# Which loads of an eight-core decoder kernel are issued at the start, and which behind the first tokens

**Profile.** One profiled execution on the slowest core, in us unless ns is written; L12 is line 12 of the kernel. 1 busy time (PEld: TensorE's weight loads), 2 busy tenths in 40 slices (PEclk: granted clock), 3 DMA queues, 4 the chain that ended last, 5 costly groups with the idle time before them and its releaser, 6 DMA issues.

```text
span 297.1 us, 5916 instructions; the slowest of 8 cores (291.7 to 297.1 us)
## 1 busy us (share of the span) xinstructions
PE 278.5 (94%) x1967; PEld 224.9 (76%) x1967; DVE 236.2 (80%) x922; ACT 195.1 (66%) x652; POOL 91.4 (31%) x132
## 2 busy tenths in 40 slices
PE   7498979899999999999999999999999999989993
PEld 4354545556998898999999999899989987556541
DVE  5657599997787889878967999876555599999776
ACT  2157999768898897658803310575698897767662
POOL 1333513537402112017732230303013514112263
PEclk9779999999999999999999999999999999999998
DMA  3998000000000000000000000000000000000001
GB/s 67 258 282 300 3 0 2 0 1 4 0 2 0 1 3 0 2 1 2 0 2 0 3 0 2 0 3 0 1 2 0 3 0 2 1 2 0 1 18 53
DMA packets 4085, 7.61 MB, mean 26 GB/s; under 512 B 463, under 2 KB 2827, under 8 KB 3928
## 3 DMA queue, kind: packets, MB, share of 16 engines
q1 hardware_dynamic: 3480, 6.15, 6.9%
q10 hardware_dynamic: 576, 1.10, 1.4%
HBM read 6.72 MB, written 0.52 MB: 24 GB/s over the span
## 4 chain that ended last, share of the span: by engine, by line
PE 73%; DVE 12%; ACT 9%; DMA 3%; issue 1%; POOL 1%; DVEq 0%; ACTq 0%
PE PM L646 10%; PE PM L607 5%; PE PM L608 5%; PE PM L609 5%; PE PM L684 5%; PE PM L580 4%; PE PM L704 4%; PE PM L854 3%; PE PM L577 3%; PE PM L461 3%; PE PM L696 2%; DMA early<-in_early_dram 2%; ACT b_p L923 2%; DVE x_sum L1657 2%; DVE xc L1696 1%; ACT b_p L931 1%
## 5 line engine op out<-in xcount | busy, mean ns | idle before, releaser
L646 PE MATMUL PM<-wdn,m_h 128*128 128x128 f32 x256 | 31.2, 275 | 0.0
L646 PEld LDWEIGHTS PM<-wdn,m_h 128*128 128x128 f32 x256 | 29.9, 192 | 0.0
L1055 ACT ACTIVATE b_p<-PM,b_nm 128x128 f32<-128x128 f32 x64 | 22.7, 376 | 5.8 <-DVE b_nm L1560 5.6
L1033 ACT ACTIVATE m_h<-PM 128x512 f32<-128x512 f32 x32 | 17.9, 599 | 13.0 <-PE PM L609 12.7
L1248 POOL TENSOR_TENSOR m_h<-m_h 128x512 f32<-128x512 f32 x16 | 17.3, 1104 | 21.6 <-ACT m_h L1033 21.6
L1533 DVE SCALAR_TENSOR_TENSOR xc<-PM,m_w,xc 128x128 f32<-128x128 f32 x56 | 18.4, 346 | 3.9 <-PE PM L646 3.1
L580 PEld LDWEIGHTS PM<-m_h 77*128 77x128 f32 x144 | 20.1, 191 | 1.4
L1261 POOL TENSOR_TENSOR b_p<-b_p,b_rs 128x512 f32<-128x512 f32 x8 | 8.7, 1098 | 39.2 <-DVE b_rs L1569 39.2
L1046 ACT ACTIVATE m_h<-PM 128x512 f32<-128x512 f32 x16 | 9.6, 601 | 16.4 <-PE PM L609 16.4
L580 PE MATMUL PM<-m_h 77*128 77x128 f32 x144 | 20.3, 274 | 0.0
L1235 POOL TENSOR_TENSOR s_rs<-s_ve,mhalf 128x2 f32<-128x2 f32 x12 | 8.7, 724 | 34.8 <-DVE s_ve L1454 34.8
(11 more groups left out here) (308 smaller groups left out, 876.2 us busy)
## 6 DMA issues: line engine op xcount, KB each, us to landing
staging<-in_L_ffn_w_up_dram SPq DMA_DIRECT2D x2, 512.0 KB
wdn<-in_L_ffn_w_down_dram SPq DMA_DIRECT2D x1, 1024.0 KB
m_h<-in_x_dram SPq DMA_DIRECT2D x4, 128.0 KB, 5.8
staging<-in_L_attn_Wq_dram SPq DMA_DIRECT2D x1, 512.0 KB
wo<-in_L_attn_Wo_dram SPq DMA_DIRECT2D x1, 512.0 KB
fw<-in_L_ffn_expert_w_dram SPq DMA_DIRECT2D x1, 512.0 KB
out_dram<-xc SPq DMA_DIRECT2D x4, 128.0 KB, 1.8
b_p<-in_fused_dram ACTq DMA_DIRECT2D x1, 448.0 KB, 7.4
```

Source lines behind the costliest of these rows:

```text
L646: last = mm(ch.PB[:, f, (e % 4) * 128:(e % 4) * 128 + 128], ch.m_h[:, 2 * e + k, b * T:b * T + T], wdn[:, 2 * e + k, :], start=(k == 0), s ...
L1033: f(ch.m_hj[:, j, :], ch.PB[:, j % 2, :], ACT.Relu).then_inc(B["relu_r"].sem, 1)
L1055: last = f(ch.b_p[:, j, :], ch.PB[:, h, i * T:i * T + T], ACT.Exp, bias=ch.b_nm[:, j:j + 1], accum_out=ch.b_sum[:, j:j + 1])
```

**Timings so far.**

- time, three runs: 299.12, 297.46 and 333.18 us, median 299.12
- profiled execution: 298.87 us; span of its slowest core 297.1 us; cores 291.7 to 297.1 us
- busy: PE, DVE, ACT, POOL: 278.5 us (94%), 236.2 (80%), 195.1 (66%), 91.4 (31%)
- chain that ended last: PE 73%, DVE 12%, ACT 9%, DMA 3%
- x tokens: 4 issues of 128 KB: 5.8 us from issue to landing (median)
- early weights: 160.0 and 206.5 KB: 6.1 us (second part) and 3.5 us (first part) from issue to landing
- fused weights, 448 KB: issued at 4.48 us, landing 7.4 us later
- gru weights, 256 KB: issued at 4.96 us, landing 8.9 us later

**Task.**

```python
def reference(x, ctx, ...):
    x = x + L0_attn(layernorm(x))             # 8 heads; out1 - lam * out2, lam from the lambdas; layernorm; @ Wo
    x = x + L0_xattn(layernorm(x), ctx)       # 3 iterations: softmax over slots, GRU
    x = x + L0_moe(layernorm(x))              # 8 experts, top 2, squared relu
    x = x + L1_attn(layernorm(x))             # 8 heads of 128, causal
    x = x + L1_xattn(layernorm(x), ctx)       # 16 heads, keys taken at strides 1, 2, 4, 8
    return x + L1_ffn(layernorm(x))           # 8 experts, thresholded gate
```

**Change tried.** SyncE issues the tokens of chains a, b and c at the start, and those of d behind the wait for a's; before, b, c and d stood behind the wait. ScalarE issues the second part of the early weights at once behind the first; before, it stood behind the wait for a's tokens. Context, fused, gru and late weights stay behind that wait. The lists of the engines are as they were.

```diff
--- before.py
+++ after.py
@@ -396,10 +396,10 @@
                 sp.dma_start(ch.cin[:], a["ctx_tok"][:, k * GB:k * GB + GB, :]).then_inc(ch.ctx_loaded, 16)
                 sp.dma_start(ch.cT[:], a["ctx_feat"][:, k * GB:k * GB + GB, :]).then_inc(ch.ctx_loaded, 16)
 
-            load_tokens(0)
+            for k in range(3):
+                load_tokens(k)
             sp.wait_ge(chains[0].x_loaded, 16)
-            for k in range(1, NCH):
-                load_tokens(k)
+            load_tokens(3)
             for k in range(NCH):
                 load_context(k)
             for place, weight in late_loads:
@@ -891,10 +891,10 @@
             f = nc.scalar.activation
 
             act.dma_start(early[:, 0:N_FIRST], a["early"][:, 0:N_FIRST]).then_inc(early_loaded, 16)
+            act.dma_start(early[:, N_FIRST:], a["early"][:, N_FIRST:]).then_inc(values_loaded, 16)
             act.wait_ge(set_vec, 1)
             f(warm[:], mhalf[:, 0:1], ACT.Exp)
             act.wait_ge(chains[0].x_loaded, 16)
-            act.dma_start(early[:, N_FIRST:], a["early"][:, N_FIRST:]).then_inc(values_loaded, 16)
             act.dma_start(fused[:, 0:sum(FUSED.values())], a["fused"]).then_inc(fused_loaded, 16)
             act.dma_start(gru[:], a["gru"]).then_inc(fused_loaded, 16)
```

**Outcome.** New time over old: 0.9911, so faster.

The changed kernel takes 295.57 us (median of 5 runs, 295.24 to 295.69), the kernel before 298.42 us (median of 5). The ratio is 0.9911, with a 95% interval of 0.9883 to 0.9940: 2.7 us faster, with an interval of 1.8 to 3.5 us. That is clear of noise and under 2%. The profiled execution took 295.24 us; its slowest core, core 6, spans 293.4 us.

A forecast was written before the change was run, and what follows sets the result against it. The head was taken as bound by loads, not yet TensorE. From 298.5 us: 3.5 us gained at the first maxima, less 0.4 for later first tokens, plus 0.3 for the clock, leaves 3.4: 295.1 us, range 292.3 to 298.0.

The forecast's parts named there:

- the cause of the wait: Head: b's tokens and the second early weights leave only after a's tokens land; VectorE stands 2.67 us at b's tokens.
- two of the named terms: Head: 0.4 us lost to later first tokens where not hidden, some 0.3 us gained from less matmul time at low clock.
- the gate that the sum was built on: VectorE's norm-bias product L1762, before a's first maxima, needs gru, landing near 12.5 to 13; maxima near 14.2 instead of 17.70.
- the first step of the argument: Head: b's tokens and second early weights both wait for a's tokens; VectorE, in program order, reaches the lambdas after 9.31 us.
- the first tokens: Start of head: a's tokens and first early part land 0.3 to 0.5 us later as some 0.75 MB shares the queues.
- the clock: TensorE in the head, at 0.65 and 0.82 granted clock: some 0.3 us gained from less matmul time at low clock.
- the forecast's 3.5 us: a's first maxima on VectorE start near 14.2 us instead of 17.70, because gru lands sooner: 3.5 us gained.
- The losing case: Head: five transfers at once delay a's tokens and identity over 1 us, gru no sooner, clock falls later; 299.5 us.
- The carry to the end: Behind the head TensorE is 94% busy with no DMA on the chain, so the 3.4 us shift should carry through.

**Why the prediction came out.**

The forecast was 295.1 us in a range of 292.3 to 298.0; measured were 295.57 us, or 2.7 us saved where 3.4 were expected. The direction, the cause of the wait and the size hold. But two of the named terms were wrong in size and largely cancelled, and the gate that the sum was built on did not close, so that the number came this close is in part luck.

**Main cause.** VectorE runs in order and came to b's tokens and then to the second part of the early weights, and both had been issued only when a's tokens had landed. With both at the start, b's statistics follow 2.4 us behind a's on all eight cores, and no core has TensorE idle for more than about 0.4 us before b's transpose; before, four of eight had 1.8 to 3.8 us, and behind that stop their granted clock fell to 0.50 for some microseconds. Either load alone at the start gave nothing: 298.97 us for the tokens and 299.14 us for the weights, beside 298.98 us. This was forecast, as both stood in the first step of the argument. With b's tokens and the weights at the start, but c's tokens behind a's, the kernel took 296.20 us, as good as the whole change (ratio 0.9918 beside 0.9911).

**Mis-sized: the first tokens.** The forecast let a's tokens land 0.3 to 0.5 us later. On the slowest core they took 5.63 us instead of 3.32, 2.3 us more. Over the eight cores a's statistics started 0.5 us later in the mean, so the term was right for a typical core. But the time is set by the worst of eight, and there it was off by almost 2 us in this execution. That is one draw: two other kernels with the same loads at the start (and VectorE held by memsets) had a's statistics at 4.56 and 4.83 us at worst, and with one of the two loads alone at the start it was 5.82 and 5.92 us (5.03 us before the change). The Trainium skill says, on the page "DMA: Bandwidth & Descriptors", section "Latency and other measured facts", that HBM latency rises under high load, from 0.2 to 2 us. The spread here, 3.3 to 5.6 us for a wait on the same 128 KB, is of that order; no run here isolates its cause.

**Mis-sized: the clock.** The forecast named 0.3 us for the matmuls at the low clock. On the slowest cores of the two profiles the stretch from TensorE's transpose of b's normed tokens to a's first maxima (VectorE's reduction L1400 over a's first scores) went from 5.33 to 3.46 us, 1.9 us, and the stretch from there to the third maxima (the third run of L1400) gave 0.7 us more. With VectorE held about 3 us by memsets ahead of b's statistics, 5 idle products (matmuls whose output is not used) that kept TensorE busy took 1.8 us off the mean core (297.6 to 295.8 us). The term was mis-sized because it took the mean clock of a stretch (0.65) as a small tax. TensorE's work in that stretch lies on the path one piece behind another, so half the clock nearly doubles it: the four score products (L461) that the first maxima wait for took 2.08 us on the slowest core before and 1.13 us after. The granted clock in the microseconds behind the gap reads 0.50, 1.2 GHz, and otherwise 1.00, 2.4 GHz. The Trainium skill has the same two states on the page "TensorE: Matmul & The Clock Gate", section "What's actually happening", and on the same page, section "HAM oscillation — how this bites in real kernels", tells of a matmul kernel that falls to half rate at each wait for a load. The trace of the kernel before agrees, with one such fall on each of the four cores that stood for 1.8 us or more.

**Wrong gate.** The forecast built its sum on a gate. It said that the norm-bias product (L1762), which stands ahead of a's maxima on VectorE and needs the fused and gru loads, would hold a's maxima at about 14.2 us. They started at 14.82 us on the slowest core, close to that, but not for that reason: gru had landed at 12.4 us (issued at 6.79, 5.6 us), and L1762 ran at 13.21 without a wait. Only one of eight cores waited for gru, 0.32 us. L1762 had waited for nothing before the change either: its row, 14.22 us on the slowest core, has no idle time before it. What sets the maxima on the slowest core now is the landing of a's tokens and, behind it, a run of dependent work 8.3 us long (6.47 to 14.82; 5.56 to 13.90 on core 0). The forecast also put gru at 12.5 to 13 us and the maxima at 14.2, which leaves 1.2 to 1.7 us between them, where 3.5 us stood (14.22 to 17.70), and gave no reason for the difference. Measured are 1.6 us (13.21 to 14.82), and the difference is TensorE's clock. So most of the clock's price was in the forecast's 3.5 us unnamed, which is why the sum came out although its clock term did not.

**The losing case** (contention delays a's tokens by over 1 us, gru lands no sooner, and the clock falls later): its first part came true on two cores of eight (a's statistics at 5.56 and 6.47 us, beside 4.13). gru landed at 12.4 us on the slowest core, where it had landed at 13.9, and the clock fell on none in the head. A delay of a's tokens moves the whole head, but it opens no gap between a and b, where the clock was lost.

**The carry to the end** held: 3.6 us gained by the third maxima, 3.7 us in the slowest core's span, 3.6 us between the two profiled executions. The medians have 2.9 us, the ratio 2.7. That the rest of the program neither adds to a gain nor takes from it is seen in the traces of all eight kernels that were run: on 46 of their 64 cores it takes 274.4 to 274.8 us from the third maxima to the end, however late these were. On the other 18 the clock falls once more behind the head, and it takes 275.7 to 276.7 us.

**What to carry to other kernels.**

When an in-order engine stands at one load, look which loads the next instructions need and move them together: the one on the chain of waits is only the last of several, and moved alone it may give nothing. Price a stop of TensorE twice, as the wait and as the dependent matmuls behind it, which ran at half the clock here, and read both from a core that stopped and one that did not. Before naming an instruction as the gate, look whether its row shows idle time. With eight cores look at all of them: a change that only removes the bad cases leaves the best core where it was and still moves the time.

**What the hardware showed that was not expected.**

- A stop of TensorE is not always followed by the low clock. With the tokens alone at the start one core idled 2.0 us and kept 1.00, with the second part alone one idled 1.9 us and kept it; one that idled 1.8 us before the change fell to 0.50 for about 3 us. All 18 cores that idled 2.3 us or more before b's transpose fell, in the kernels without added idle products.
- The first idle products, which every kernel here issues from 1.3 us on, run at half the rate of the later ones although the granted clock is recorded as 1.00 from the start. Weight loads of the idle products start 0.64 us apart, and on core 1 after the change they are 0.3 us apart from 5.3 us on. On core 2 they keep 0.64 us up to 6.6 us. There the idle products end late and a's first transpose, ready at the same time, starts at 7.53 instead of 6.72 us. The two rows, core 1 and then core 2, of TensorE:

```profile
1.32 5.56 PE L419 MATMUL PM<-wvi 128*128 128x384 f32 x10 [1.32 <-DVE wvi L1331]
6.72 0.38 PE L432 MATMUL PM<-early,xn 128*128 128x128 f32 x2
```

```profile
1.32 6.37 PE L419 MATMUL PM<-wvi 128*128 128x384 f32 x10 [1.32 <-DVE wvi L1331]
7.53 0.38 PE L432 MATMUL PM<-early,xn 128*128 128x128 f32 x2
```

- The clock also falls once far behind the head, on some cores and not on others: on 14 cores between 265 and 280 us (two before the change, three after) and on four between 30 and 50 us. In the run with delay and idle products the cores with it were 0.8 to 2.0 us longer (296.0 to 296.6 us beside 294.6 to 295.2), with TensorE 4.66 of 5 us busy just before. Counted from the third maxima, such a core takes 1 to 2 us more to its end. No run here shows what sets this fall off.
